# Token-side gates in three gated expert stages, and a re-split normalisation in the first experts' stage

## The diff under test

In the gated stages the gates, multiplied by tanh(g) (and 0.3 in l2f), now act on the tokens' side: each expert's down product goes to a PSUM tile of its own, and VectorE adds gate times that tile to x, two instructions of 128x128 for each expert. The spreading matmuls, the one-hot matrix and its load of 1 MB, the f16 split and the multiplication of the hidden values are gone. LAG is 2 in all three, l1f's up products have three pairs of banks instead of two, and l2f's output bias is added apart. In l0f epsilon is added on ScalarE, the product of gate and reciprocal deviation is formed on GpSimd (for the last expert ScalarE's Sqrt and VectorE's reciprocal take the place of GpSimd), and x itself is the accumulator. GpSimd makes w_lo of pieces 4 to 6 in the following attention (before: 4 and 5 in l0f, 6 and 7 in the attention), and of piece 7 in l1f. In the attentions the last group's weighing comes before the turning of the last but one. The core of the diff:

```diff
 def normed_experts(nc, k, ln, prep=(), packs=()):
+    def guard(act, e):
+        act.wait_ge(s_var, e + 1)
+        nc.scalar.activation(frs[e % 2], fmv[e % 2][:, :, 1], ACT.Identity, bias=k.norm_eps).then_inc(s_std, 1)
     def scalar(act):
...
+            if e >= 2:
+                guard(act, e - 2)
...
+        guard(act, E - 2)
         nc.scalar.preload_act_table_set("sqrt_and_others")
+        act.wait_ge(s_var, E)
+        nc.scalar.activation(frs[1], fmv[1][:, :, 1], ACT.Sqrt, bias=k.norm_eps).then_inc(s_std, 1)
     def pool(pool):
...
-            pool.wait_ge(s_var, e + 1)
-            nc.gpsimd.tensor_tensor(frs[e % 2], frs[e % 2], k.mhalf[:, 0:T], ALU.pow).then_inc(s_rs, 1)
-            if 3 <= e < 7:
-                for half in range(2):
-                    L.make_lo(nc, pool, 4 + (e - 3) // 2, 2 * ((e - 3) % 2) + half, 4)
+            if e < E - 1:
+                pool.wait_ge(s_std, e + 1)
+                nc.gpsimd.tensor_tensor(frs[e % 2], frs[e % 2], k.mhalf[:, 0:T], ALU.pow).then_inc(s_rs, 1)
+                pool.wait_ge(s_rs, e + 1)
...
+                nc.gpsimd.tensor_tensor(fw[e % 2], frs[e % 2], k.G[:, :, e:e + 1]..., ALU.mult).then_inc(s_fw, 1)
     def vector(dve):
...
-            st.link(dve, ins)
-            nc.vector.tensor_scalar(frs[e % 2], fmv[e % 2][:, :, 1], 1e-6, None, ALU.add).then_inc(s_var, 1)
+            ins.then_inc(s_var, 1)
+            dve.wait_ge(s_var, e + 1)
...
-            dve.wait_ge(s_rs, e + 1)
-            st.link(dve, nc.vector.tensor_tensor(fw[e % 2], frs[e % 2], k.G[:, :, e:e + 1]..., ALU.mult))
+            if e < E - 1:
+                dve.wait_ge(s_fw, e + 1)
+            else:
+                dve.wait_ge(s_std, E)
+                st.link(dve, nc.vector.reciprocal(frs[1], frs[1]))
+                st.link(dve, nc.vector.tensor_tensor(fw[1], frs[1], k.G[:, :, e:e + 1]..., ALU.mult))
             for t in range(T):
-                ... acc[:, t, :] = Z * fw + acc
+                ins = nc.vector.scalar_tensor_tensor(k.x[:, t, :], Z[e % 2][:, t, :], fw[e % 2][:, t:t + 1], k.x[:, t, :], ALU.mult, ALU.add)
-        st.link(dve, nc.vector.scalar_tensor_tensor(k.x[:, :, :], acc, k.tanh_g[:, 1:2], k.x[:, :, :], ALU.mult, ALU.add))

 class Gated:
-    LAGS = {"swiglu": (5, 4, 4), "gelu": (3, 2, 1), "relu2": (4, 4, 4)}
+    LAG = 2
-        self.ring = 2 if kind == "swiglu" else 4
+        self.ring = 3 if kind == "swiglu" else 4
-        self.y = k.ps[:, 6:8, 0:D]
-        self.wide = lambda u: k.ps[:, 4 + u % 2, :]
+        banks = (6, 7) if kind == "swiglu" else (4, 6)
+        self.y = lambda u: k.ps[:, banks[u % 2], :]
     def tensor(self, pe):
         for s in self.steps():
             if s < U:
                 self.ups(pe, s)
-            ... turn_gates, shared downs, wait for GT2
-            u = s - self.LAG + 1
-                for i, e in enumerate(es):
-                    ins = nc.tensor.matmul(self.wide(n)[:, i * N:(i + 1) * N], k.one_hot[:, g * P:(g + 1) * P], k.GT2[:, :], ...)
+            if s >= self.LAG:
+                self.down(pe, s - self.LAG)
     def down(self, pe, u):
-            pe.wait_ge(self.s_h, n + 1)
-            h = self.gated[n % 2]
+            pe.wait_ge(self.s_raw, u + 1)
+        if u >= 2:
+            pe.wait_ge(self.s_sum, u - 1)
-    def gate(self, dve, u):
-            ins = nc.vector.tensor_tensor(out[:, 0:n], raw[:, 0:n], wide[:, 0:n], ALU.mult)
+    def add(self, dve, u):
+        dve.wait_ge(self.s_dn, u + 1)
+        for n, blocks in enumerate(self.sums(u)):
+            for t in range(T):
+                gate = self.scale if u in self.shared else k.G[:, t, g:g + 1]
+                ins = nc.vector.scalar_tensor_tensor(k.x[:, t, :], self.y(u)[:, n * N + t * P:n * N + (t + 1) * P], gate, k.x[:, t, :],
+                                                     ALU.mult, ALU.add)
...
     def pool(self, pool):
+        if self.late is not None:
+            pool.wait_ge(self.f.s_G, self.f.at)
+            self.k.loads.make_lo(self.nc, pool, self.late)
     def vector(self, dve):
-        ... hidden(0), gates with hidden(1) midway, hidden(2), split_gates
+        ... hidden(0), gates with hidden(1) midway
         for s in self.steps():
             if early <= s < U and self.kind != "gelu":
                 self.hidden(dve, s)
-            u = s - self.LAG + 1
-            if 0 <= u < U and u not in self.shared:
-                self.gate(dve, u)
+            if s >= self.LAG:
+                self.add(dve, s - self.LAG)

 attention, last groups
-        for g in range(GROUPS - 1):
+        for g in range(GROUPS - 2):
             self.turn_out(pe, g)
         self.weigh(pe, GROUPS - 1)
-        self.turn_out(pe, GROUPS - 1)
+        for g in (GROUPS - 2, GROUPS - 1):
+            self.turn_out(pe, g)
 attention_stage, GpSimd
-            pool.wait_ge(a.s_nm, a.b_nm + 1)
-        for p in pieces:
-            for part in range(4):
-                k.loads.make_lo(nc, pool, p, part, 4)
+        for g in range(GROUPS if pieces else 0):
+            pool.wait_ge(a.s_nm, a.b_nm + g + 1)
+            for i in range(3 * g, 3 * g + 3):
+                k.loads.make_lo(nc, pool, pieces[i // 4], i % 4, 4)
```

More of the change, by code:

```diff
@@ L138, in __init__ @@
         self.k = k
-        self.s = {n: k.sem("in_" + n) for n in ("x", "early", "ctx", "first", "first_rows", "consts", "l0f_aux", "l0f_dn", "l1x", "l1f_dn", "gating", "l2x",
+        self.s = {n: k.sem("in_" + n) for n in ("x", "early", "ctx", "first", "first_rows", "consts", "l0f_aux", "l0f_dn", "l1x", "l1f_dn", "l2x",
                                                 "l2m", "l3x", "l2f_dn", "l3f_dn")}
@@ L211, in sync @@
             self.piece(nc, sp, p)
-        for name, dst in (("gating", k.gating), ("l2m", k.w["l2m"]), ("l3x", k.w["l3x"]), ("l1f_dn", k.dn["l1f"])):
+        for name, dst in (("l2m", k.w["l2m"]), ("l3x", k.w["l3x"]), ("l1f_dn", k.dn["l1f"])):
             self.whole(nc, sp, name, dst, d[name])
@@ L574, in normed_experts @@
     frs, fw = [[k.small[:, base + at + T * i:base + at + T * (i + 1)] for i in range(2)] for at in (40, 48)]
-    s_up, s_act, s_xb, s_R, s_var, s_rs, s_gtp, s_gT, s_beta = [k.sem(f"{tag}_{n}") for n in (
-        "up", "hidden", "residual", "summed", "var", "rstd", "gates_tp", "gates_T", "beta")]
+    s_up, s_act, s_xb, s_R, s_var, s_std, s_rs, s_fw, s_gtp, s_gT, s_beta = [k.sem(f"{tag}_{n}") for n in (
+        "up", "hidden", "residual", "summed", "var", "var_eps", "rstd", "gated_rstd", "gates_tp", "gates_T", "beta")]
     s_dn, k.l0f_var = k.l0f_downs, s_var
@@ L666, in vector @@
         f.pick_vector(dve)
-        f.weigh_vector(dve)
+        f.weigh_vector(dve, scale=k.tanh_g[:, 1:2])
         for p in (2, 3):
@@ L716 @@
 class Gated:
-    LAGS = {"swiglu": (5, 4, 4), "gelu": (3, 2, 1), "relu2": (4, 4, 4)}
+    LAG = 2
     def __init__(self, nc, k, tag, kind, gi, units, shared, feed, b1=None, b2=None, make=(), ln=None, src=None, done=None):
-        self.done = done
+        self.done, self.late = done, None
         self.nc, self.k, self.tag, self.kind, self.gi, self.f = nc, k, tag, kind, gi, feed
         self.units, self.shared, self.b1, self.b2, self.make, self.ln, self.src = units, shared, b1, b2, make, ln, src
-        self.ring = 2 if kind == "swiglu" else 4
-        self.LAG, *self.turn = self.LAGS[kind]
+        self.ring = 3 if kind == "swiglu" else 4
@@ L735, in __init__ @@
         self.RAW = self.LAG + 2
[L736 to L740, removed]
+        self.s_up, self.s_act, self.s_raw, self.s_dn, self.s_sum, self.s_Gtp, self.s_GT, self.s_b2 = [k.sem(f"{tag}_{n}") for n in (
+            "up", "act", "hidden", "down", "added", "gates_tp", "gates_T", "output_bias")]
@@ L749, in cols @@
+        self.scale = k.tanh_mix[:, 0:1] if kind == "gelu" else k.tanh_g[:, gi:gi + 1]
     def cols(self, u):
         return N * (2 if self.kind == "gelu" else len(self.units[u]))
-    def gated_before(self, u):
-        return sum(1 for v in range(u) if v not in self.shared)
     def banks(self, u):
@@ L759, in banks, with sums @@
         if self.kind == "swiglu":
-            return [(2 * (u % 2), [2 * e for e in es]), (2 * (u % 2) + 1, [2 * e + 1 for e in es])]
+            at = 2 * (u % self.ring)
+            return [(at, [2 * e for e in es]), (at + 1, [2 * e + 1 for e in es])]
         return [(u % 4, [2 * es[0], 2 * es[0] + 1] if self.kind == "gelu" else es)]
-    def downs(self, u):
+    def sums(self, u):
         es = self.units[u]
-        return [(2 * es[0] + i, i) for i in range(2)] if self.kind == "gelu" else [(e, i) for i, e in enumerate(es)]
+        if self.kind == "gelu":
+            return [[(2 * es[0] + i, i) for i in range(2)]]
+        if u in self.shared:
+            return [[(e, i) for i, e in enumerate(es)]]
+        return [[(e, i)] for i, e in enumerate(es)]
     def steps(self):
@@ L772, in tensor @@
     def tensor(self, pe):
-        nc, k, f, L, U = self.nc, self.k, self.f, self.k.loads, len(self.units)
```

(121 more changed lines are left out.)

61 lines of the change are left out of this document (22 added, 39 removed).

## The program it belongs to

```python
# layer 0: 8 experts, top 2, each with its own layer norm over x + out
out   = gelu(x @ w1[e] + b1[e]) @ w2[e] + b2[e]
res   = xn + out
y     = sum_e gates[n, e] * ((res - mu) * rsqrt(var + 1e-6) * gamma[e] + beta[e])
# layer 1: 32 experts, top 4, and 4 shared blocks with gate 1
y     = sum_e G[n, e] * ((silu(xn @ gate_w[e].T) * (xn @ up_w[e].T)) @ down_w[e].T) + shared
# layer 2: attention over a latent input m, then 8 experts, top 2
y     = xn + 0.3 * sum_e G[n, e] * (gelu(m @ w1[e] + b1[e]) @ w2[e] + b2[e])
# layer 3: 8 experts, top 2, and one shared, relu squared
y     = sum_e G[n, e] * (relu(xn @ w1[e].T) ** 2 @ w2[e].T) + shared
# each:  x = x + tanh(g) * y
```

## Where the time went without the edit

| what | value |
|---|---|
| time, median of 3 runs | 281.42 us (280.78 to 282.69) |
| profiled execution: time / span of its slowest core | 280.75 us / 279.0 us |
| spans of the 8 cores | 274.8 to 279.0 us |
| busy: PE, DVE, ACT, POOL | 232.8, 171.2, 155.6, 45.5 us |
| chain that ended last | PE 54%, DVE 28%, ACT 8%, issue 5% |
| largest lines on that chain | L553 (up) 11%, L818 (gated down) 10%, L1378 (attention maxima) 8% |
| PE / DVE / POOL busy from 42 to 58 us (l0f) | 16.00, 13.39, 10.09 us of 16 |
| PE / DVE / ACT busy from 93 to 128 us (l1f) | 33.32, 19.70, 24.80 us of 35 |

### Its profile

The page is one execution under the profiler, slowest core; times in us unless marked ns, Lnnn a source line. Parts: engine busy times, 40 slices in busy tenths (PEclk is TensorE's granted clock), DMA queues, the critical chain, the costliest instruction groups (busy, mean ns, idle before and its releaser), DMA issues.

```text
span 279.0 us, 4682 instructions; the slowest of 8 cores (274.8 to 279.0 us)
## 1 busy us (share of the span) xinstructions
PE 232.8 (83%) x1719; PEld 162.8 (58%) x1719; DVE 171.2 (61%) x511; ACT 155.6 (56%) x284; POOL 45.5 (16%) x63
## 2 busy tenths in 40 slices
PE   7789999958787989999994888858697898778865
PEld 2478599943344569999962454534344595345455
DVE  2737766997991673655556981285833344794493
ACT  3756797913586757779225365253467561556450
POOL 7000234760330004458200000000000000000000
PEclk9975999998999999999997799995999599999999
DMA  6999219981012000940000000000000000000000
GB/s 132 321 335 307 102 32 295 311 332 53 17 58 78 0 2 27 345 168 13 0 2 0 0 0 2 0 3 17 2 0 17 25 0 2 1 0 2 1 0 21
DMA packets 7104, 21.09 MB, mean 76 GB/s; under 512 B 1188, under 2 KB 3620, under 8 KB 6440
## 3 DMA queue, kind: packets, MB, share of 16 engines
q1 hardware_dynamic: 7080, 20.78, 23.4%
HBM read 19.99 MB, written 0.13 MB: 72 GB/s over the span
## 4 chain that ended last, share of the span: by engine, by line
PE 54%; DVE 28%; ACT 8%; issue 5%; DMA 2%; SPq 1%; DVEq 0%; ACTq 0%
PE ps L553 11%; PE ps L818 10%; DVE small L1378 8%; PE ps L1197 4%; PE ps L1237 4%; PE ps L1223 3%; PE ps L597 3%; PE ps L105 2%; PE ps L1172 2%; PE ps L793 2%; DMA consts<-in_consts 2%; ACT P L1337 1%; PE ps L1005 1%; PE ps L117 1%; PE ps L1246 1%
## 5 line engine op out<-in xcount | busy, mean ns | idle before, releaser
L1378 DVE TENSOR_REDUCE small<-ps 128x2 f32<-128x512 f32 x64 | 41.4, 687 | 5.2 <-PE ps L1197 5.0
L1337 ACT ACTIVATE P<-ps 128x1024 f32<-128x1024 f32 x32 | 31.4, 1021 | 22.1 <-PE ps L1223 22.0
L553 PE MATMUL ps<-x_hi,w_hi 128*128 128x256 f16 x129 | 35.8, 277 | 1.8 <-DVE P L892 1.3
L1197 PE MATMUL ps<-KZ,Qs 128*128 128x256 f16 x128 | 24.9, 295 | 13.7 <-DVE small L1378 8.2
L177 POOL TENSOR_TENSOR w_lo<-ring,w_hi 128x256 f16<-128x256 f32 (+2 forms) x25 | 28.1, 1140 | 48.6 <-ACT ring L168 38.6
L553 PE MATMUL ps<-x_lo,w_hi 128*128 128x256 f16 x129 | 35.9, 278 | 0.0
L553 PE MATMUL ps<-x_hi,w_lo 128*128 128x256 f16 x129 | 35.9, 278 | 0.0
L105 PE MATMUL ps<-NM 128*128 128x512 f16 x106 | 30.5, 421 | 4.8 <-DVE small L683 2.9
L818 PE MATMUL ps<-w_down,PH 128*128 128x128 f32 x224 | 30.2, 281 | 0.7 <-DVE PH L912 0.6
L818 PEld LDWEIGHTS ps<-w_down,PH 128*128 128x128 f32 x224 | 27.8, 195 | 1.8 <-DVE PH L912 1.2
L892 DVE SCALAR_TENSOR_TENSOR P<-ps,PL 128x512 f32<-128x512 f32 (+1 forms) x23 | 15.5, 679 | 17.5 <-PE ps L553 14.4
(11 more groups left out here) (279 smaller groups left out, 393.4 us busy)
## 6 DMA issues: line engine op xcount, KB each, us to landing
ring<-in_l1f_up SPq DMA_DIRECT2D x9, 512.0 KB, 5.8
w_down<-in_l1f_dn SPq DMA_DIRECT2D x1, 2304.0 KB, 19.2
ring<-in_l0f_up SPq DMA_DIRECT2D x4, 512.0 KB, 9.6
w_down<-in_l0f_dn SPq DMA_DIRECT2D x1, 2048.0 KB, 20.5
l0f_aux<-in_l0f_aux SPq DMA_DIRECT2D x1, 1108.0 KB, 14.0
gating<-in_gating SPq DMA_DIRECT2D x1, 1056.0 KB, 10.8
w_down<-in_l2f_dn SPq DMA_DIRECT2D x1, 1024.0 KB, 8.0
ring<-in_l2f_up SPq DMA_DIRECT2D x2, 512.0 KB, 6.7
```

Source lines behind the costliest of these rows:

```text
L553: ins = nc.tensor.matmul(out, w[:, at:at + P], x[:, :], start=(n == 0), stop=(n == 2))
L1197: ins = nc.tensor.matmul(k.ps[:, j % 2, t * N:(t + 1) * N], k.Qs[:, g, t * P:(t + 1) * P], k.KZ[:, self.group_keys(g), j, :], start=True, ...
L1337: nc.scalar.activation(k.P32[:, u % 4, :], s, ACT.Exp, scale=self.scale).then_inc(self.s_ex, 1)
L1378: nc.vector.tensor_reduce(self.mx[:, g % 2, :, j], k.ps[:, j % 2, :].rearrange("p (t n) -> p t n", t=T), X_AXIS, ALU.max).then_inc(self.s_ ...
```

## Forecast, written ahead of the run

TensorE was taken to bound the gated stages and, late in l0f, VectorE; savings of 4 + 4.5 + 0.5 + 2 = 11 us, about half a microsecond given back to the attention, gave 271.0 us, range 267.0 to 276.5.

## Timing with the edit

The edit saved 4.7% of the run time.

The kernel takes 268.59 us (median; 267.1 to 268.92) against 281.42 us for the one before: a ratio of 0.9527, 95% interval 0.9465 to 0.9588, so 4.7% faster. All medians and ratios here leave out slow executions (one die long at a lower clock, or over 1.5% above the kernel's fastest), as one of 292.78 us of the kernel before, with which its median would be 282.06. The forecast was 271.0 us (267.0 to 276.5). One of the kernel after's executions was profiled; its slowest core has a span of 265.3 us where the kernel before had 279.0.

The account below looks back on a forecast made before the run.

Parts of the forecast that it names:

- 4 + 4.5 + 0.5: Gated stages: savings forecast for l1f (4 us), l2f (4.5 us) and l3f (0.5 us).
- l1f: forecast 4: l1f: 0.22 us of gate spreading gone for 16 units (3.5 us), earlier start, costlier tail; 4 us less.
- a start 1.3 us earlier: Start of l1f: a third pair of banks lets the third unit start before the first hidden tile; 1.3 us.
- a tail that gives back 0.8: End of l1f: additions to x behind the last down products, with LAG 2, give back about 0.8 us.
- The way to the other side: l1f additions at 1.02 us a pair make VectorE the bound, w_lo slows attention 5 us: 285 us; slower by over 1%: 0.03.
- l2f: forecast 4.5: l2f: eight spreadings, the wait for gates, and an end drain of three units and bias matmuls gone; 4.5 us.
- the wait ahead of the first down product: l2f: TensorE no longer waits for gates to be split, turned and copied; 1.23 us of that wait showed.
- l3f: forecast 0.5: l3f: TensorE loses work, VectorE gets nine pairs of additions in place of four multiplications; 0.5 us less.
- The first experts' stage: forecast 2: l0f: VectorE loses epsilon, gate product and last x update, w_lo moves out; TensorE's 3.1 us per expert bounds; 2 us won.
- The attentions: forecast half a microsecond of loss: Attention: GpSimd has 12 parts instead of 8, giving back about half a microsecond.

## Afterwards

### Why the forecast of 271.0 us held, and which of its terms did not

**The main cause.** The kernel became 4.7% faster (268.59 us against 281.42), and about 9.5 of the 12.8 us come from putting the gates on the tokens' side in the three gated stages (l1f, l2f, l3f), with the shorter distance between up and down products and the PSUM banks that this frees: with those stages alone put back the kernel took 278.11 us. The forecast had 9 us for them (4 + 4.5 + 0.5), and the direction and the sum were right; measured by stage it was 4.4, 3.5 and 1.5. That the sum fitted is in part luck: l2f brought 1 us less than forecast and l3f, through the clock, 1 us more.

**l1f: forecast 4, measured 4.4 us.** The forecast counted 0.22 us of spreading matmuls for each of 16 units (3.5 us), a start 1.3 us earlier through a third pair of PSUM banks, and a tail that gives back 0.8. The stage went from 50.41 to 46.01 us on the median core, a unit (two experts) from 2.43 to 2.20 us, and with the third pair of banks alone taken away the stage took 1.23 us more. What is left for the tail is then, by difference, 3.5 + 1.2 - 4.4 = 0.3 us. TensorE stayed the bound, as forecast, because VectorE needs 1.94 us a unit.

**The way to the other side did not come about.** It was that VectorE's small additions to x run at the slow pace of 1.02 us a pair that another of its instructions showed beside GpSimd, so that VectorE bounds l1f. They took 1.25 us for four, with GpSimd at work beside them as without. The slowed instructions read both tensors from SBUF; the additions read one of them from PSUM. The Trainium skill, GPSIMD Engine Reference, section Key points, says that GpSimd shares its SBUF interfaces with VectorE, with contention for VectorE's instructions that have two SBUF inputs. The traces agree: a pair with two SBUF inputs took 0.61 us alone and 1.47 beside GpSimd.

**l2f: forecast 4.5, measured 3.5 us. This term was too large.** From the gates' first matmul to the stage's end l2f took 20.59 us before (median of the cores) and 17.09 after. The forecast took the output bias at the end as gone; it moved to the middle, where turned gates, their copy on ScalarE and four matmuls stand in TensorE's order ahead of the next unit's up products. There one down product follows another after 2.64 us instead of 1.55, and with the bias left out l2f took 15.78 us, 1.3 less on every core, which is more than the 1.0 us missing in the medians. The forecast also took the wait ahead of the first down product as gone; the wait for the turned gates is, but one of 1.53 us for ScalarE's Gelu, behind its table load, stands there now. And part of the 3.5 us is the clock: before, the granted clock fell in this stage on every core (0.50 for 5 us on core 0), while in the kernel after every core stayed at 1.00. The quickest core of any kernel with the old gated stages took 19.25 us, 2.2 more than the 17.09; how much of the rest is the clock was not isolated.

**l3f: forecast 0.5, measured 1.5 us.** On the three cores whose TensorE ran at the full clock before, the stage went from 17.8 to about 17.5 us, 0.3 us less, near the forecast. But before, five of eight cores took 19.0 to 20.7 us there. Here is the kernel before on core 1, the slowest of them, whose down products were at the low clock (windows: us, busy us and instructions of PE, PEld, DVE, ACT, POOL, PEclk, DMA share, GB/s), then core 1 of the kernel after:

```profile
267.00:272.00 5.00, 4.44 (x23) 4.01 (x23) 2.26 (x4) 0.00 (x0) 0.00 (x0) 0.55 0.01 3
```

```profile
255.00:260.00 5.00, 2.44 (x18) 1.94 (x16) 4.70 (x16) 0.00 (x0) 0.00 (x0) 1.00 0.00 0
```

With a granted clock of 0.55, near the 1.2 GHz level, TensorE was the bound of l3f; in the kernel after it works at 1.00, and VectorE (4.70 us busy of 5) sets the end. The stage now takes 17.4 to 17.5 us on every core. With the gated stages put back it was at 19.0 to 20.7 us again. That the clock stayed up with the new stages was seen; what in them keeps it up was not isolated.

**The first experts' stage: forecast 2, measured 1.8 us, and 2.6 against the kernel with that stage put back.** TensorE's 3.1 us per expert bounds it again up to the last two, behind which VectorE's work ends the stage, much as forecast. Moving GpSimd's making of w_lo (the low part of the weights) out of the stage is about half: with that alone put back the stage took 1.4 us more in the medians, 1.0 between the quickest cores. In the time of the slowest core the whole part does not show: put back, the kernel took 268.85 us (ratio 0.9565, 0.9524 to 0.9606), which does not separate from the 268.59 us; the median core's span grew by 2.4 us.

**The attentions: forecast half a microsecond of loss, measured a gain of 2.8 us in the three stretches that hold nothing else. This step pointed the wrong way.** The forecast saw only GpSimd's added work there. It costs nothing that shows: with 4 parts of w_lo instead of 12 the first attention took the same 25.97 us. How the parts are placed may count: with the first experts' stage as before and 8 parts in one run, instead of 12 spread over the attention's groups, it took 26.38, 0.4 more. And the forecast passed over the changed order at each attention's end (the last group's weighing ahead of the turning of the last but one), which is worth 0.64 us in each of those three (1.9 us of the 2.8; 2.6 if the fourth attention, which scatters too much to be read, gains the same): with the old order alone the kernel took 270.80 us. Of the 0.9 us left, the 0.3 in the projected attention was not traced. The order's gain, which was not foreseen, is as large as the 2.4 us by which the result lies under the forecast; that the result still fell in the range of 267.0 to 276.5 us owes to the range's width and not to this step.

### What to carry to other kernels

A scaling that costs a broadcast matmul ahead of a product may be moved behind it where it is a value per partition, if the engine that takes it over stays under the bound of the unit: compare per unit, here 1.94 us on VectorE with 2.20 on TensorE. Read every hunk of a diff against the chain, also the two-line one: an order on TensorE that put a ready product behind a transpose waiting for a copy cost 0.64 us in each of three places that could be read. Side work taken from the end of a stage doesn't vanish but sits in the engine's order wherever it is put: l2f's bias, moved to the middle, still costs 1.3 us. Whether it would be free in the 1.53 us in which TensorE waits ahead of the first down product was not tried.

### What the runs showed of the hardware

VectorE's instructions with both tensors in SBUF slow down while GpSimd works on large tiles (a pair of 128x128: 0.61 us alone, 1.02 to 1.47 beside tiles of 128x256, 0.60 beside one of 128x2), and those with one tensor in PSUM don't (four additions: 1.25 us either way). The granted TensorE clock of a short stage differed from core to core in one execution: in l3f of the kernel before it was 0.55 for five microseconds on core 1, whose stage took 20.65 us, and 1.00 throughout on core 0, whose stage took 17.77. The Trainium skill, TensorE: Matmul & The Clock Gate, Part 1, names the low state as the default, which activity releases. On both of these cores TensorE had waited 1.84 us for the gates just before, so that wait alone doesn't decide, and no run here tells what made some of the cores drop and not others.
